# Second attention: scores from each head's own 32 rows, and outputs turned and divided in two parts

## The chip, the cores and the metric

The kernel runs on the eight cores of one Trainium2 chip. All cores run the same program on their own data: four sequences of 512 tokens, two cores to a sequence, each core with the queries of 256 tokens. The time is the device time of the slowest core in microseconds (us); lower is better.

Each core has five engines that work side by side and meet at semaphores: TensorE (PE, matmuls and transposes into PSUM), VectorE (DVE), ScalarE (ACT), GpSimd (POOL) and SyncE (SP, here only transfers). PSUM has eight banks of 512 floats in each of 128 partitions.

## What is computed

Two layers, each an attention and a feed-forward part, with a layer norm behind each. The change is in the second attention (`_L1_attn_ref`):

```python
xn = (X - mu) * jax.lax.rsqrt(var + EPS) * gamma + beta
q, k, v = jnp.split(xn @ W_in + b_in, 3, axis=-1)
q, k, v = (to_heads(q), to_heads(k), to_heads(v))    # 16 heads of 8 dimensions
q, k = (_rope(q), _rope(k))
scores = jnp.einsum('bhqd,bhkd->bhqk', q, k) / jnp.sqrt(jnp.float32(DH))
attn = jax.nn.softmax(scores, axis=-1)
ctx = jnp.einsum('bhqk,bhkd->bhqd', attn, v)
return ctx.transpose(0, 2, 1, 3).reshape(b, s, d) @ W_out + b_out + X
```

Behind it come a layer norm and a mixture of experts with a router.

## The kernel before

The program has four stages, one function each; every stage has one function for every engine, and what these write is the engine's program, in that order. There is no scheduler: the order is the order of the code, and a wait on a semaphore holds everything that stands behind it on its engine.

The second attention is `layer1_attention`, ordered by `Plan1`. The 16 heads are cut into W = 4 groups of J = 4. `M.Q1` and `M.K1` hold, for each group, 128 rows: head j of the group has rows 32j to 32j + 31. Of these, 24 rows carry the eight dimensions in parts of 16 bits (high times high, high times low, low times high), and row 32j + 31 carries the negative maximum of each query's scores (in Q1) and a one (in K1); the rest is zero. So one matmul over the 32 rows of a head gives scores with the maximum taken off.

A group passes through these steps:

1. `score_max` (L1143, "maxima matmuls"): scores with queries as rows, over 31 rows of a head, two heads at a time, into two PSUM banks; four such pairs in a group. VectorE reduces each pair to negative maxima (L1269) and counts `freed`. `turn_max` (L1152) transposes the maxima of the group, and VectorE adds them to the group's Q1 (L1275).
2. GpSimd makes four copies of Q1, `M.Q1m`, each with the rows of all heads but one set to zero (L1111), and counts `spread`. Between groups it cuts expert weights into halves of 16 bits (the `Cutter`, L155, L158, L161).
3. `score_t(k, j)` (L1163, "key-major scores"): two matmuls of 128 keys by 256 queries over all 128 rows of K1 and of the masked copy, into bank 4 + n % 3, where n counts head steps. It waits until the exponential three steps back has left the bank (`exp_done`) and, at a group's first half, for the copy.
4. ScalarE takes the exponential of each (L1241), 32 in all, into a ring of twelve.
5. `product(k)` (L1182): probabilities times V, eight matmuls in four column groups of 32, one for each head; a column of ones in V gives the softmax's denominator. The outputs of a group are taken out of PSUM by ScalarE (L1245), those of group 2 (`SPARE`) by VectorE (L1285).

`tensor` writes this order by hand: in each group three scores, the product of the half before, maxima matmuls of the next group, scores, the turn of the next maxima, a product, the last score.

Behind the last product, all on the path to the next stage: eight transposes of the outputs (L1225, four groups by two query tiles), the division by the denominators on VectorE (L1291 a reciprocal of 16 heads, L1292 a multiplication of 128 columns, for each query tile), five filler matmuls (L1136, `warm`, which compute nothing that is used), two transposes of the context (L1230), copies on ScalarE (L1257), the output projection (L1233), and the layer norm on VectorE. A head step is a score, its exponential and its part of a product.

Of the kernel before, what the change touches and what calls it, by code (L numbers as in the profile page):

```python
# [15 lines left out]
F16 = mybir.dt.float16  # L16
I32 = mybir.dt.int32
ALU = mybir.AluOpType
# [4 lines left out]
P = 128  # L23
# [5 lines left out]
SQ = S // CPB  # L29
# [1024 lines left out]


# [26 lines left out]
def layer1_attention(nc, M):  # L1082
# [11 lines left out]
    spread = sem("spread")  # L1094
# [8 lines left out]
    def gpsimd(pool):  # L1103
        cutter, per = Cutter(nc, pool, M), NCHUNK - M.cuts[4] // 3

        for g in range(W):
            pool.wait_ge(freed, A.place[("turn", g)] + 1)
            if g >= 2:
                pool.wait_ge(st_ready, J * A.SPG * (g - 1))
            for j in range(J):  # L1110
                nc.gpsimd.tensor_scalar(M.Q1m[:, J * (g % 2) + j, :], M.Q1[:, g, :], M.headrows[:, j:j + 1], 1.0, ALU.mult, ALU.mult)\  # L1111
                  .then_inc(spread, 1)
            cutter.steps(M.cuts[4] + 3 * (per * g // W), M.cuts[4] + 3 * (per * (g + 1) // W))

        pool.wait_ge(M.rstd_out, 1)
        for t in range(NQ):
            ins = nc.gpsimd.tensor_scalar(M.x[:, t, :], M.x[:, t, :], M.mv[:, t, 0:1], M.rstd[:, t:t + 1], ALU.subtract, ALU.mult)
        ins.then_inc(doubled, 1)
        pool.wait_ge(doubled, 1)
        own_x = M.x[:, 0:NQ, :]  # L1120
        nc.gpsimd.tensor_tensor(own_x, own_x, own_x, ALU.add).then_inc(doubled, 1)
        pool.wait_ge(doubled, 2)
        nc.gpsimd.tensor_tensor(own_x, own_x, M.bo[:].rearrange("p (o d) -> p o d", o=1).broadcast_to([P, NQ, D]),
                                ALU.add).then_inc(doubled, 1)

    def tensor(pe):
# [28 lines left out]
        def score_t(k, j):  # L1155
# [4 lines left out]
            if first == 0:  # L1160
                pe.wait_ge(spread, J * g + j + 1)
            for i in range(2):
                mm = pe.matmul(PS[:, 4 + n % 3, i * SQ:(i + 1) * SQ], M.K1[:, g, (first + i) * P:(first + i + 1) * P],  # L1163
                               M.Q1m[:, J * (g % 2) + j, :], start=True, stop=True)
# [36 lines left out]
        for g in range(W):  # L1201
# [15 lines left out]
            emit(uses[4:])  # L1217
        product(K - 1)


        pe.wait_ge(spare_out, 1)
        pe.wait_ge(o_out, W - 1)
        for t in range(NQ):
            for w in range(W):
                mm = pe.transpose(PS[:, t, w * P:(w + 1) * P], M.o1[:, w, t * P:(t + 1) * P], M.ident[:])  # L1225
            mm.then_inc(oT, 1)
        warm(7, M.fill["l1_divide"])
        for t in range(NQ):
            pe.wait_ge(cx, t + 1)
            pe.transpose(PS[:, 2 + t, 0:P], M.cx[:, t, :], M.ident[:]).then_inc(cxT, 1)  # L1230
# [5 lines left out]
    def scalar(act):  # L1236
# [18 lines left out]
        for t in range(NQ):  # L1255
            act.wait_ge(cxT, t + 1)
            nc.scalar.activation(M.cxT[:, t, :], PS[:, 2 + t, 0:P], ACT.Copy).then_inc(cxT_c, 1)  # L1257
# [4 lines left out]
    def vector(dve):  # L1262
# [25 lines left out]
        for t in range(NQ):  # L1288
            dve.wait_ge(oT, t + 1)
            heads = PS[:, t, :].rearrange("p (h e) -> p h e", e=32)  # L1290
            link(nc.vector.reciprocal(M.rden[:, t, :], heads[:, :, DH1]))  # L1291
            nc.vector.tensor_tensor(M.cx[:, t, :].rearrange("p (h e) -> p h e", e=DH1), heads[:, :, 0:DH1],  # L1292
                                    over(M.rden[:, t, :], DH1), ALU.mult).then_inc(cx, 1)
# [275 lines left out]
def build(nc, I, out):  # L1569
    M = Memory()  # L1570
    M.I, M.out = I, out
    with ExitStack() as ctx:
# [60 lines left out]
        def halves(c):  # L1633
            if c < NPAT:
# [11 lines left out]
        M.rT, M.tri, M.headrows = qs.take([NE]), qs.take([NE * NE]), qs.take([4])  # L1646
# [9 lines left out]
                 (M.gb1, I["gb1"]), (M.Wo1, I["Wo1"]), (M.rT, I["rT"]), (M.tri, I["tri"]), (M.headrows, I["headrows"]),  # L1656
# [29 lines left out]
        M.Q1m = t1.take([2 * 4, SQ], F16)  # L1686
# [123 lines left out]
```

## Time and profile before

| What | Before |
|---|---|
| median of three runs | 243.25 us (242.49 to 246.11) |
| the profiled execution | 244.43 us |
| its span (core 7, the slowest) | 242.8 us |
| spans of the eight cores | 237.5 to 242.8 us |
| PE busy | 201.4 us (83%) |
| DVE, ACT, POOL busy | 151.9, 147.1, 109.9 us |
| second attention in core 7's span | from 168 to 206 us |

The busy share is an average over stages with different limits. What a change in one stage is worth is read from that stage: from the chain that ended last there, and from the idle time of the engine that the others wait for. Matmuls are pipelined: a duration in the trace includes the way through the array, so the distance between two starts tells more than a duration. "x2" in a row are instructions merged; "[0.26 <-POOL ...]" is idle time ahead of a row and what ended it. Times are counted from the start of the span.

### The profile page before, as it was taken

How to read it: one execution, taken by the hardware profiler on the slowest of the kernel's cores; microseconds unless marked ns; L12 is line 12 of the kernel's file. 1: busy time of each engine (PE TensorE's matmuls, PEld its weight loads, DVE VectorE, ACT ScalarE, POOL GpSimd, SP SyncE). 2: the span in 40 equal slices, each digit the busy share in tenths (PEclk: the TensorE clock that was granted, in tenths of full speed). 3: DMA queues.
4: the chain of work that ended last, by engine and by line, in shares of the span. 5: the costliest groups of instructions: out<-in, count | busy, mean ns of one | idle time of the engine just before them, and what ended most of it. 6: DMA issues, size and time to landing. Idle time of an engine off the chain costs nothing.

```text
span 242.8 us, 4765 instructions; the slowest of 8 cores (237.5 to 242.8 us)
## 1 busy us (share of the span) xinstructions
PE 201.4 (83%) x1354; PEld 105.8 (44%) x1354; DVE 151.9 (63%) x309; ACT 147.1 (61%) x342; POOL 109.9 (45%) x145
## 2 busy tenths in 40 slices
PE   6859679889789769889988975998889888899961
PEld 2222244333344335584542522453233334578951
DVE  0434759889987977175361566554987503389883
ACT  2337749998997993204763564410077773799990
POOL 1035556899999972833417070123176790000000
PEclk9967758999999999999999999899999999999999
DMA  5796731001010169861001111004100000000000
GB/s 132 191 241 149 227 120 45 3 5 39 1 46 0 45 142 308 225 192 43 1 1 47 43 43 46 0 0 145 41 1 1 3 3 0 0 3 1 4 0 22
DMA packets 18264, 15.54 MB, mean 64 GB/s; under 512 B 2880, under 2 KB 15168, under 8 KB 18240
## 3 DMA queue, kind: packets, MB, share of 16 engines
q1 hardware_dynamic: 17520, 14.66, 22.4%
q10 hardware_dynamic: 720, 0.59, 0.8%
q8 instruction: 11, 0.18, 0.3%
q14 instruction: 13, 0.11, 0.2%
HBM read 11.38 MB, written 0.13 MB: 47 GB/s over the span
## 4 chain that ended last, share of the span: by engine, by line
PE 42%; DVE 15%; issue 14%; POOL 14%; ACT 9%; DMA 3%; ACTq 1%; DVEq 1%; POOLq 0%; SPq 0%
POOL exp_ring L332 5%; POOL exp_ring L330 5%; PE PS L436 5%; PE PS L1182 3%; PE PS L392 3%; PE PS L1163 3%; DVE turned L1269 3%; PE PS L405 3%; PE PS L417 2%; DMA k_stack<-qk_parts 2%; ACT exp_ring L1415 2%; PE PS L837 2%; ACT exp_ring L1404 2%; DVE turned L190 1%; PE PS L396 1%
## 5 line engine op out<-in xcount | busy, mean ns | idle before, releaser
L661 DVE TENSOR_REDUCE neg_max<-PS 128x2 f32<-128x1024 f32 x32 | 38.0, 1213 | 7.9 <-PE PS L405 7.9
L332 POOL TENSOR_TENSOR exp_ring<-exp_ring 128x512 f32<-128x512 f32 x21 | 27.9, 1329 | 3.4 <-POOL exp_ring L330 0.5
L1241 ACT ACTIVATE exp_ring<-PS 128x512 f32<-128x512 f32 x32 | 17.1, 608 | 17.3 <-PE PS L1163 17.1
L405 PE MATMUL PS<-k_stack,q_stack 96*128 96x512 f16 x64 | 21.7, 434 | 7.0 <-ACT exp_ring L574 4.0
L417 PE MATMUL PS<-ident,exp_ring 128*128 128x128 f32 x128 | 21.0, 288 | 6.1 <-POOL exp_ring L332 4.0
L573 ACT ACTIVATE exp_ring<-PS,neg_max 128x512 f32<-128x512 f32 x32 | 22.4, 699 | 5.2 <-DVE neg_max L661 5.1
L417 PEld LDWEIGHTS PS<-ident,exp_ring 128*128 128x128 f32 x128 | 15.0, 147 | 19.5 <-issue 18.3
L436 PE MATMUL PS<-warm 128*128 128x512 f16 x72 | 21.5, 413 | 1.9 <-DVE warm L684 1.9
L271 ACT ACTIVATE turned<-PS 128x512 f32<-128x512 f32 x27 | 16.4, 609 | 10.6 <-PE PS L417 10.5
L1269 DVE TENSOR_REDUCE turned<-PS 128x2 f32<-128x1024 f32 x16 | 18.8, 1220 | 6.2 <-PE PS L1143 6.2
L574 ACT ACTIVATE exp_ring<-PS,neg_max 128x512 f32<-128x512 f32 x32 | 22.5, 702 | 0.0
L161 POOL TENSOR_TENSOR expert_halves<-w_stage,expert_halves 128x512 f16<-128x512 f32 x18 | 21.0, 1166 | 1.9
L155 POOL TENSOR_SCALAR expert_halves<-w_stage 128x512 f16<-128x512 f32 x18 | 11.1, 616 | 23.3 <-DVE qk_parts L1005 6.2
L330 POOL TENSOR_SCALAR exp_ring<-exp_ring,cc 128x512 f32<-128x512 f32 x21 | 14.9, 710 | 10.2 <-DVE cc L673 10.2
L837 PE MATMUL PS<-warm 128*128 128x512 f16 x74 | 19.3, 392 | 0.0
L405 PEld LDWEIGHTS PS<-k_stack,q_stack 96*128 96x128 f16 x64 | 5.4, 108 | 24.9 <-issue 24.2
L1375 PE MATMUL PS<-expert_halves,exp_ring 128*128 128x128 f16 x72 | 12.9, 219 | 2.3 <-DVE exp_ring L1501 2.3
L1501 DVE SCALAR_TENSOR_TENSOR exp_ring<-turned,exp_ring 128x512 f16<-128x512 f32 x18 | 12.3, 688 | 2.4 <-ACT exp_ring L1415 2.2
L429 PE MATMUL PS<-turned,V 128*64 128x512 f32 x48 | 12.9, 616 | 1.0 <-DVE rms L709 1.0
L158 POOL TENSOR_SCALAR w_stage<-w_stage 128x512 f32<-128x512 f32 x20 | 12.5, 627 | 2.4 <-POOL expert_halves L155 2.0
L1377 PE MATMUL PS<-expert_halves,exp_ring 128*128 128x128 f16 x72 | 12.9, 219 | 0.0
L1376 PE MATMUL PS<-expert_halves,exp_ring 128*128 128x128 f16 x72 | 12.9, 219 | 0.0
(240 smaller groups left out, 443.7 us busy)
## 6 DMA issues: line engine op xcount, KB each, us to landing
w_stage<-in_fcT SPq DMA_DIRECT2D x8, 256.0 KB, 2.8
k_stack<-in_piwT SPq DMA_DIRECT2D x1, 2048.0 KB, 10.4
w_stage<-in_prT SPq DMA_DIRECT2D x8, 256.0 KB, 2.9
k_stack<-qk_parts SPq DMA_DIRECT2D x7, 128.0 KB, 4.7
q_stack<-o_squared SPq DMA_DIRECT2D x6, 128.0 KB, 2.3
k_stack<-o_squared SPq DMA_DIRECT2D x6, 128.0 KB, 2.3
q_stack<-qk_parts SPq DMA_DIRECT2D x5, 128.0 KB, 4.8
w_stage<-in_patT SPq DMA_DIRECT2D x2, 256.0 KB, 6.0
```

The source lines that it names most:

```text
L161: nc.gpsimd.tensor_tensor(lo, w, hi, ALU.subtract).then_inc(M.cut, 1)
L330: nc.gpsimd.tensor_scalar(c, c, M.cc[:, n % 8:n % 8 + 1], 1.0, ALU.mult, ALU.mult).then_inc(weighed, 1)
L332: nc.gpsimd.tensor_tensor(a, a, c, ALU.add).then_inc(joined[1], 1)
L405: mm = pe.matmul(PS[:, bank + half, :], stack(M.Qs, g, 2 * j + half)[:, qt * P:(qt + 1) * P], stack(M.Ks, g, 2 * j + half), start=True, st ...
L417: mm = pe.transpose(PS[:, 6, kt * P:(kt + 1) * P], M.Pr[:, 2 * n % PRING, kt * P:(kt + 1) * P], M.ident[:])
L436: pe.matmul(PS[:, 7, :], M.warm[:, 0:P], M.warm[:], start=True, stop=True)
L573: nc.scalar.activation(out[0], PS[:, bank, :], ACT.Exp, bias=neg[0], accum_out=M.s1[:, qt, 2 * g + j:2 * g + j + 1])
L574: nc.scalar.activation(out[1], PS[:, bank + 1, :], ACT.Exp, bias=neg[1], accum_out=M.s2[:, n % 8:n % 8 + 1]).then_inc(exp_done, 1)
L661: nc.vector.tensor_reduce(M.nm0[:, n % 4, :], PS[:, bank:bank + 2, :], AX.X, ALU.max, negate=True).then_inc(maxed, 1)
L837: pe.matmul(PS[:, bank, :], M.warm[:, 0:P], M.warm[:], start=True, stop=True)
L1241: nc.scalar.activation(M.Pr[:, n % RING, :], PS[:, 4 + n % 3, :], ACT.Exp, scale=A.scale).then_inc(exp_done, 1)
L1269: nc.vector.tensor_reduce(cols, PS[:, bank:bank + 2, :], AX.X, ALU.max, negate=True).then_inc(freed, 1)
```

## The change

It has two parts, both in `layer1_attention`.

**Scores.** The masked copies, GpSimd's loop over groups, the semaphore `spread`, the table `headrows` with its load, and the tile `M.Q1m` are gone. `score_t` multiplies the 32 rows of head j in K1 with the same 32 rows of Q1. Only the first score of a group waits, for VectorE's addition of the group's maxima (`freed`). GpSimd cuts its four remaining weight chunks in one go.

**Outputs.** The transposes of groups 0 to 2 stand ahead of the last product on TensorE, into the banks that the last maxima have left (`turned_bank`), and VectorE divides these 12 heads (`divide(0, W - 1, 0)`). Behind the last product TensorE waits for the last output and for both divisions, transposes group 3 alone, and VectorE divides its four heads. The context is transposed into other banks (`spare_bank`).

```diff
     def gpsimd(pool):
-        cutter, per = Cutter(nc, pool, M), NCHUNK - M.cuts[4] // 3
-
-        for g in range(W):
-            pool.wait_ge(freed, A.place[("turn", g)] + 1)
-            if g >= 2:
-                pool.wait_ge(st_ready, J * A.SPG * (g - 1))
-            for j in range(J):
-                nc.gpsimd.tensor_scalar(M.Q1m[:, J * (g % 2) + j, :], M.Q1[:, g, :], M.headrows[:, j:j + 1], 1.0, ALU.mult, ALU.mult)\
-                  .then_inc(spread, 1)
-            cutter.steps(M.cuts[4] + 3 * (per * g // W), M.cuts[4] + 3 * (per * (g + 1) // W))
+        Cutter(nc, pool, M).steps(M.cuts[4], 3 * NCHUNK)
...
             if n >= 3:
                 pe.wait_ge(exp_done, n - 2)
-            if first == 0:
-                pe.wait_ge(spread, J * g + j + 1)
+            if first == 0 and j == 0:
+                pe.wait_ge(freed, A.place[("turn", g)] + 1)
             for i in range(2):
-                mm = pe.matmul(PS[:, 4 + n % 3, i * SQ:(i + 1) * SQ], M.K1[:, g, (first + i) * P:(first + i + 1) * P],
-                               M.Q1m[:, J * (g % 2) + j, :], start=True, stop=True)
+                mm = pe.matmul(PS[:, 4 + n % 3, i * SQ:(i + 1) * SQ], rows(M.K1, g, j, 32)[:, (first + i) * P:(first + i + 1) * P],
+                               rows(M.Q1, g, j, 32), start=True, stop=True)
...
+        def turn_outputs(first, last):
+            for t in range(NQ):
+                for w in range(first, last):
+                    mm = pe.transpose(PS[:, A.turned_bank(t), w * P:(w + 1) * P], M.o1[:, w, t * P:(t + 1) * P], M.ident[:])
+                mm.then_inc(oT, 1)
+
+        pe.wait_ge(freed, len(A.order))
+        pe.wait_ge(o_out, SPARE)
+        pe.wait_ge(spare_out, 1)
+        turn_outputs(0, W - 1)
         product(K - 1)
-
-
-        pe.wait_ge(spare_out, 1)
         pe.wait_ge(o_out, W - 1)
-        for t in range(NQ):
-            for w in range(W):
-                mm = pe.transpose(PS[:, t, w * P:(w + 1) * P], M.o1[:, w, t * P:(t + 1) * P], M.ident[:])
-            mm.then_inc(oT, 1)
+        pe.wait_ge(cx, NQ)
+        turn_outputs(W - 1, W)
         warm(7, M.fill["l1_divide"])
         for t in range(NQ):
-            pe.wait_ge(cx, t + 1)
-            pe.transpose(PS[:, 2 + t, 0:P], M.cx[:, t, :], M.ident[:]).then_inc(cxT, 1)
+            pe.wait_ge(cx, NQ + t + 1)
+            pe.transpose(PS[:, A.spare_bank(t), 0:P], M.cx[:, t, :], M.ident[:]).then_inc(cxT, 1)
...
         link = Links(dve, own)
-        for t in range(NQ):
-            dve.wait_ge(oT, t + 1)
-            heads = PS[:, t, :].rearrange("p (h e) -> p h e", e=32)
-            link(nc.vector.reciprocal(M.rden[:, t, :], heads[:, :, DH1]))
-            nc.vector.tensor_tensor(M.cx[:, t, :].rearrange("p (h e) -> p h e", e=DH1), heads[:, :, 0:DH1],
-                                    over(M.rden[:, t, :], DH1), ALU.mult).then_inc(cx, 1)
+
+        def divide(first, last, before):
+
+            own_heads, own_dims = slice(J * first, J * last), slice(J * first * DH1, J * last * DH1)
+            for t in range(NQ):
+                dve.wait_ge(oT, before + t + 1)
+                heads = PS[:, A.turned_bank(t), :].rearrange("p (h e) -> p h e", e=32)[:, own_heads, :]
+                link(nc.vector.reciprocal(M.rden[:, t, own_heads], heads[:, :, DH1]))
+                nc.vector.tensor_tensor(M.cx[:, t, own_dims].rearrange("p (h e) -> p h e", e=DH1), heads[:, :, 0:DH1],
+                                        over(M.rden[:, t, own_heads], DH1), ALU.mult).then_inc(cx, 1)
+
+        divide(0, W - 1, 0)
+        divide(W - 1, W, NQ)
```

The order on TensorE at the end of the second attention, before: the last score, the last product (32 columns by 256), eight transposes of outputs, five fillers, two transposes of the context, the projection.

```order
L1163 MATMUL PS<-turned,k_stack 128x256 x2
L1182 MATMUL PS<-exp_ring,V 32x256 x8
L1225 MATMUL PS<-ident,turned 128x128 x8
L1136 MATMUL PS<-warm 128x512 x5
L1230 MATMUL PS<-ident,turned 128x128 x2
L1233 MATMUL PS<-q_stack,turned 128x128 x2
```

The same place in the changed program; its scores read Q1 itself, which lies in the tile named qk_parts.

```order
L1159 MATMUL PS<-qk_parts,k_stack 128x256 x2
L1218 MATMUL PS<-ident,turned 128x128 x6
L1178 MATMUL PS<-exp_ring,V 32x256 x8
L1218 MATMUL PS<-ident,turned 128x128 x2
L1132 MATMUL PS<-warm 128x512 x5
L1232 MATMUL PS<-ident,turned 128x128 x2
L1235 MATMUL PS<-q_stack,turned 128x128 x2
```

Six of the eight transposes have moved ahead of the last product; the fillers stand where they stood, behind the last transpose.

The order on GpSimd through the second attention, before, from its first masked copies on: four copies, one weight chunk (three instructions), and so on.

```order
L1111 TENSOR_SCALAR turned<-qk_parts,q_stack 128x256 x4
L155 TENSOR_SCALAR expert_halves<-w_stage 128x512
L158 TENSOR_SCALAR w_stage<-w_stage 128x512
L161 TENSOR_TENSOR expert_halves<-w_stage,expert_halves 128x512
L1111 TENSOR_SCALAR turned<-qk_parts,q_stack 128x256 x4
```

The same place in the changed program, the last chunk and what follows it, the doubling of the residual.

```order
L155 TENSOR_SCALAR expert_halves<-w_stage 128x512
L158 TENSOR_SCALAR w_stage<-w_stage 128x512
L161 TENSOR_TENSOR expert_halves<-w_stage,expert_halves 128x512
L1113 TENSOR_SCALAR x_tokens<-x_tokens,mv,rstd 128x128 x2
L1117 TENSOR_TENSOR x_tokens<-x_tokens 128x256
L1119 TENSOR_TENSOR x_tokens<-x_tokens,q_stack 128x256
```

The copies are gone, and nothing that TensorE's scores wait for is left on GpSimd.

## Rows read from the trace of the kernel before

**Rows 1.** Spans and mean granted clocks: the slowest core.
```profile
core 7: 242.8 us, clock 0.958
```
**Rows 2.** Chain of work that ended last, 174 to 206 us: share by line.
```profile
by line: PE PS L1182 24.8%; PE PS L1163 23.9%; issue 10.4%; DVE turned L1269 9.2%; PE PS L1143 8.4%; PE PS L1136 5.7%; ACT exp_ring L1241 3.8%; PE PS L1225 3.3%; PE PS L1152 2.6%; DVE stats L1065 1.6%; POOL turned L1111 1.5%; DVE x_tokens L
```
**Rows 3.** Who waited for whom, 176 to 202 us: waiter, releaser, total, times, longest.
```profile
ACT exp_ring L1241 <- PE PS L1163: 17.1, 9, 11.4
```
**Rows 4.** ScalarE's timeline: start, duration, line, operation, output<-input, count, idle before.
```profile
176.54 3.54 ACT L1241 ACTIVATE exp_ring<-PS 128x512 f32<-128x512 f32 x7 [11.36 <-PE PS L1163]
180.92 0.60 ACT L1241 ACTIVATE exp_ring<-PS 128x512 f32<-128x512 f32 x1 [0.84 <-PE PS L1163]
...
187.50 2.29 ACT L1241 ACTIVATE exp_ring<-PS 128x512 f32<-128x512 f32 x4 [0.70 <-PE PS L1163]
...
193.99 2.07 ACT L1241 ACTIVATE exp_ring<-PS 128x512 f32<-128x512 f32 x4 [0.73 <-PE PS L1163]
...
199.29 0.60 ACT L1241 ACTIVATE exp_ring<-PS 128x512 f32<-128x512 f32 x1 [0.53 <-PE PS L1163]
201.16 0.39 ACT L1245 ACTIVATE turned<-PS 128x256 f32<-128x256 f32 x1 [1.27 <-PE PS L1182]
```
**Rows 5.** VectorE's timeline, the maxima of group 1 added to its queries.
```profile
180.21 0.41 DVE L1275 TENSOR_TENSOR qk_parts<-qk_parts,PS 128x256 f16<-128x256 f16 x1
```
**Rows 6.** GpSimd's timeline at the boundary from group 0 to group 1.
```profile
180.80 1.84 POOL L1111 TENSOR_SCALAR turned<-qk_parts,q_stack 128x256 f16<-128x256 f16 x4 [1.28 <-DVE qk_parts L1275]
```
**Rows 7.** TensorE's timeline at both boundaries, a third transpose and a third score.
```profile
180.76 0.40 PE L1143 MATMUL PS<-k_stack,qk_parts 31*128 31x512 f16 x4
181.42 1.29 PE L1163 MATMUL PS<-turned,k_stack 128*128 128x256 f16 x6 [0.26 <-POOL turned L1111]
...
183.64 0.39 PE L1143 MATMUL PS<-k_stack,qk_parts 31*128 31x512 f16 x2
183.96 0.83 PE L1163 MATMUL PS<-turned,k_stack 128*128 128x256 f16 x6
...
187.69 1.29 PE L1163 MATMUL PS<-turned,k_stack 128*128 128x256 f16 x6
...
191.89 0.41 PE L1152 MATMUL PS<-ident,turned 128*128 128x128 f32 x2 [0.83 <-DVE turned L1269]
...
194.84 0.38 PE L1163 MATMUL PS<-turned,k_stack 128*128 128x256 f16 x2 [0.32 <-ACT exp_ring L1241]
```
**Rows 8.** TensorE's timeline: last score, then turned outputs, fillers, turned context.
```profile
198.75 0.39 PE L1163 MATMUL PS<-turned,k_stack 128*128 128x256 f16 x2
...
201.69 1.06 PE L1225 MATMUL PS<-ident,turned 128*128 128x128 f32 x8 [0.63 <-ACT turned L1245]
202.59 1.24 PE L1136 MATMUL PS<-warm 128*128 128x512 f16 x5
203.67 0.41 PE L1230 MATMUL PS<-ident,turned 128*128 128x128 f32 x2
```
**Rows 9.** VectorE's timeline: the division, and two short operations later.
```profile
202.42 0.26 DVE L1291 RECIPROCAL turned<-PS 128x16 f32<-128x16 f32 x1 [5.64 <-PE PS L1225]
202.78 0.29 DVE L1292 TENSOR_TENSOR turned<-PS,turned 128x128 f32<-128x128 f32 x1
...
206.97 0.17 DVE L1077 RECIPROCAL rx<-std 128x2 f32<-128x2 f32 x1 [0.49 <-ACT std L1073]
...
210.91 0.17 DVE L1457 TENSOR_TENSOR turned<-PS,turned 128x16 f32<-128x16 f32 x1
```
**Rows 10.** Groups by line, 176 to 202 us: count, busy us, mean ns, idle before.
```profile
L1163 PEld LDWEIGHTS PS<-turned,k_stack 128*128 128x128 f16 x64 | 4.5, 96 | 8.5 <-issue 8.1
```
**Rows 11.** TensorE's timeline, 199.06 to 199.20 us only: starts of the last product.
```profile
199.07 0.43 PE L1182 MATMUL PS<-exp_ring,V 128*32 128x256 f32 x3
```
**Rows 12.** Stretches: width, busy time and count by engine, granted TensorE clock, DMA.
```profile
149.00:152.00 3.00, 1.40 (x25) 0.95 (x26) 0.56 (x3) 0.28 (x1) 0.52 (x1) 0.78 0.00 0
...
194.00:200.00 6.00, 5.14 (x59) 2.28 (x58) 0.42 (x1) 4.73 (x9) 5.44 (x8) 1.00 0.01 3
```

More of the change, by code:

```diff
@@ L1053, in out_bank, with turned_bank, spare_bank @@
         return 2 - self.bank(("turn", self.W - 1)) if g == self.SPARE else 7
+    def turned_bank(self, t):
+        return self.bank(("turn", self.W - 1)) + t
+    def spare_bank(self, t):
+        return self.out_bank(self.SPARE) + t
 class Norm:
@@ L1093, in layer1_attention @@
     doubled, oT, cx, cxT, cxT_c, y, own = (sem(n) for n in ("doubled", "oT", "cx", "cxT", "cxT_c", "y", "own"))
-    spread = sem("spread")
     norm = Norm(nc, M, NQ, sem("var"), sem("std"))
@@ L1256, in scalar @@
             act.wait_ge(cxT, t + 1)
-            nc.scalar.activation(M.cxT[:, t, :], PS[:, 2 + t, 0:P], ACT.Copy).then_inc(cxT_c, 1)
+            nc.scalar.activation(M.cxT[:, t, :], PS[:, A.spare_bank(t), 0:P], ACT.Copy).then_inc(cxT_c, 1)
         norm.roots(act)
@@ L1645, in build @@
         M.bqk, M.bv, M.bo, M.gb1 = qs.take([4]), qs.take([D]), qs.take([D]), qs.take([2])
-        M.rT, M.tri, M.headrows = qs.take([NE]), qs.take([NE * NE]), qs.take([4])
+        M.rT, M.tri = qs.take([NE]), qs.take([NE * NE])
         parts = Arena(qk[:].rearrange("p a b c d -> p (a b c d)").bitcast(F32))
@@ L1655, in build @@
                  (M.sin, I["sin"]), (M.bqk, I["bqk"]), (M.bv, I["bv"].broadcast_to([P, D])), (M.bo, I["bo"].broadcast_to([P, D])),
-                 (M.gb1, I["gb1"]), (M.Wo1, I["Wo1"]), (M.rT, I["rT"]), (M.tri, I["tri"]), (M.headrows, I["headrows"]),
+                 (M.gb1, I["gb1"]), (M.Wo1, I["Wo1"]), (M.rT, I["rT"]), (M.tri, I["tri"]),
                  (M.Q1[3::4, :, :], I["qband"].rearrange("r (w t) -> r w t", w=4)),
@@ L1685, in build @@
         M.negm = t1.take([2 * NQ, P]).rearrange("p (b q) c -> p b q c", q=NQ)
-        M.Q1m = t1.take([2 * 4, SQ], F16)
         att1 = layer1_attention(nc, M)
@@ L1790 @@
         "sfcT": laid(row("L1_ffn_shared_fc").T), "sprT": laid(row("L1_ffn_shared_proj").T),
-        "ident": np.eye(P, dtype=np.float32), "eps": np.full((P, 1), EPS_LN, np.float32), "headmean": headmean, "sel4": sel4, "headrows": headrows,
+        "ident": np.eye(P, dtype=np.float32), "eps": np.full((P, 1), EPS_LN, np.float32), "headmean": headmean, "sel4": sel4,
         "tie": np.triu(np.full((P, P), TIE, np.float32), 1), "qband": np.zeros((32, 4 * SQ), np.float16), "kband": kband,
```

1 line of the change is left out of this document (removed).

## The prediction

> **What bounds the kernel now.** I read the spans of the cores first. Core 7 is the slowest with 242.8 us [rows 1]; the profiled execution took 244.43 us, so 1.63 us lie around its span, and the median of the three runs shown is 243.25 us. The change touches one stage, the second attention, which lies at 168 to 206 us of that span. Next I read the chain of work that ended last, cut to this stage [rows 2]: TensorE's lines lead it (L1182, products of probabilities and V, and L1163, key-major scores), VectorE's maxima (L1269) and GpSimd's copies (L1111) are short links, and ScalarE's exponentials (L1241) hold under 4%. The waits say the same [rows 3]: ScalarE waited 17.1 us for L1163, of which 11.4 us are the time before its first exponential, so 5.7 us lie inside the stage. ScalarE's timeline shows where [rows 4]: seven exponentials take 3.54 us, that is (3.54 - 0.60) / 6 = 0.49 us from one to the next, and then come gaps, each ended by a score. So the stage is worth as much as scores arrive sooner. Behind the last exponential (199.29 us) stands a serial tail: last product, output taken at 201.16 us, eight transposes, the division, five fillers, transposes of the context [rows 4].
>
> **Part 1: the scores.** At the boundary from group 0 to group 1 VectorE adds the maxima until 180.21 + 0.41 = 180.62 us [rows 5]; GpSimd starts the four masked copies at 180.80 us, (1.84 - 0.48) / 3 = 0.45 us apart [rows 6], and each score waits for its copy: three scores from 181.42 us, the third 1.29 - 0.38 = 0.91 us later at 182.33 us [rows 7]. The changed scores read Q1 itself, so three things go: the copies, the wait for them, and (new) the turn of the matrix from 31-row tiles to the whole array between maxima and scores. I follow the third score, since the product of the group before is queued right behind it and everything later behind that product.
> - First boundary. The third score then needs only its bank, which the exponential at 180.92 us frees. A score follows the end of an exponential by 0.15 us: the one at 193.99 us ends at 194.59, and with two waits in a row the score comes at 194.84; with one wait I take 0.10 less. That gives 180.92 + 0.60 + 0.15 = 181.67 us instead of 182.33: **0.66 us**. The first score is not the limit: the maxima matmuls start at 180.76 us and stream about 0.22 us (five fillers of the same 512 columns take 203.67 - 202.59 = 1.08 us [rows 8]), so it goes at 180.98.
> - Maxima matmuls at 183.64 us, then scores at 183.96: 0.32 us apart, 0.22 us stream and 0.10 us of turning. The next score is of the same row group as one of the maxima, so it waits for the stream and saves the **0.10 us**. From here ScalarE, products and maxima move together by 0.76 us.
> - Second boundary, the same pattern: scores at 187.69 us, the third at 187.69 + 0.91 = 188.60. Its bank comes free 0.75 us behind the exponential of 187.50 us, moved to 186.74: 187.49 us, a gain of 1.11 in all, so **0.35 us** more, and **0.10 us** more at the next maxima. Total 1.21.
> - The transpose at 191.89 us waits for VectorE's last maxima, whose matmuls moved by 1.11 us. The score behind it now has to turn the matrix from the whole array to row tiles: **0.10 us back**. Total 1.11.
> - Third boundary: no first-score wait (the copy was ready), but the score at 194.84 us had two waits in a row, of which one goes: 0.10 us; with rounding **1.14 us** in all at the last exponential.
>
> The two halves of a score share a row group and stay in series, 0.11 us each as now, so a score alone is not faster; that four row groups can run at once is shown by the maxima, four matmuls in 0.40 us where one takes 0.39 [rows 7]. No row shows scores that do so. Bounds: if scores and maxima never overlap and turn as before, the two 0.10 us at maxima go and 0.94 us is left; below that lies rival 1; if every saving of a turn (about eight of 0.10 us) survives, 1.9 us. I take 1.14, because the waits that make most of it are read from rows.
>
> A rule speaks against this part. The trace shows ScalarE, which empties the scores, idle for 5.7 us inside the stage [rows 3], so its own pace is not the limit now. The Trainium skill (TensorEngine Tiling (Array Packing), PSUM Bottleneck) warns that tiles speed up TensorE and not the engines that empty PSUM. By that rule part 1 would be worth nothing and the whole change 0.65 us; by the waits it is worth 1.14 us. I go by the waits and keep the other as rival 5.
>
> GpSimd's side costs nothing: 16 copies of 0.48 us vanish and its four weight chunks run straight on, earlier; whoever waits for them waits behind 208 us. If that cover were gone it would only be better covered. The dropped table is one small transfer of twenty before 150 us; I cost it at nothing, and it can only shorten the queue.
>
> **Part 2: the tail.** Before, eight transposes (201.69 us, 0.11 us apart) follow the last output, and five fillers then hold TensorE until the context can be turned at 203.67 us [rows 8]. Now six of the eight stand ahead of the last product. Let e be the start of the last exponential. Its score lies at e - 0.54 (198.75 us [rows 8] against 199.29), ends its 0.22 us at e - 0.32, the turn to the whole array ends at e - 0.22, six transposes take 0.14 + 5 x 0.11 = 0.69 us, and a turn of 0.10 us lets the product start at e + 0.57. The last head's part cannot start before e + 0.60 + 0.15 = e + 0.75. So the six are hidden with 0.18 us to spare. Queued behind the new wait for two divisions are only the two last transposes and the fillers; the divisions end near e + 1.7 (two pairs of 0.36 + 0.29 us [rows 9], from the third transpose at e + 0.4 on), the last output is out at e + 2.26 (201.16 + 0.39 - 199.29), so this wait hides too. Behind the output stand two transposes instead of eight, from e + 2.40 on (201.69): 6 x 0.11 = **0.65 us** less before the fillers, which end at e + 2.40 + 0.25 + 1.08 = e + 3.73 instead of e + 4.38 (203.67). For that to count, the last two divisions must be ready: 128x4 and 128x32 instead of 128x16 and 128x128. No row has these shapes; from below the 128x2 reciprocal and the 128x16 operation at 0.17 us each, from above the old 0.26 and 0.29 us, with 0.10 us between the two of a pair [rows 9]. From e + 2.76 on (first transpose 0.30 us, then a semaphore) two pairs of 0.44 us end at e + 3.64 and, with 0.15 us, let the second context turn go at e + 3.79, as the fillers do; two pairs of 0.65 us let it go at e + 4.2 instead of e + 4.5, 0.3 us of gain. The shapes are nearest to the lower rows, so I take 0.65.
>
> **Sum.** 1.14 + 0.65 = 1.8 us. Against its own time 244.43 - 1.8 = 242.6 us; against the median of the runs shown, 243.25 - 1.8 = **241.5 us**.
>
> **The rivals.**
> 1. The scores get longer. Their two halves load two sets of weights into one row group, 96 ns each [rows 10]. If the second load no longer hides under the first half's stream, the score ahead of each product is 0.10 us longer; ten such places on the path (eight products, two exponentials that wait for a late score) take 1.0 us of the 1.14, and 0.8 us in all are left: 242.5 us. For it: no row has a 32-row score. Against it: the halves now lie 0.11 us apart although they too load into the same rows.
> 2. Slower than before: the last product. If its column groups run one after another, the three first heads take 12 x 0.216 = 2.59 us from e + 0.57, the last head starts at e + 3.16 instead of e + 0.75, 2.4 us later, and the sum is 0.6 us worse than before: 243.9 us. It decides against the change from 1.8 us of delay on. Against it: the last product starts in three column groups within 0.14 us [rows 11], although in program order four records of the first head stand ahead of the second head's. The Trainium skill (TensorE: Matmul & The Clock Gate, The mechanism) calls matmuls strictly first in, first out, which would make this rival the forecast; the row differs, and the measurement decides.
> 3. The clock. It read 1.00 at the end of the stage, and 0.78 on average, so in part the lower level of 1.2 GHz, from 149 to 152 us, where TensorE was busy 1.40 us of 3.00 [rows 12]. Scores on a quarter of the rows and no wait between them leave TensorE less busy. At half clock a product (0.87 us) and two scores (0.43 us) of a cycle of (199.29 - 193.99) / 2 = 2.65 us cost 1.3 us more: one such cycle leaves 242.8 us, all eight cost 10 us and end near 252 us. Against it: TensorE is busy 5.14 of 6.00 us now, mostly with products, which stay.
> 4. More than the sum: every turn's saving survives (1.9 us), and the maxima, which VectorE paces, come a little sooner as well: 2.6 to 3.0 us, 240.4 us.
> 5. ScalarE's own pace is the limit, so part 1 gives nothing: 0.65 us, 242.6 us. Against it: its 5.7 us of waiting inside the stage.
>
> **How the numbers follow.** Forecast 0.64, rival 1 0.14, rival 2 0.05, rival 3 0.08, rival 4 0.07, rival 5 0.02. Two per cent (4.9 us) is about what a measurement of this kernel can tell from no change. Only a far larger gain than rival 4's (0.03) or most of rival 3's cycles (0.04) leave that band; 0.93 stays within. The range reaches from rival 4 with half a microsecond of spread, 239.9 us, to rival 1 and one cycle of rival 3 with the same, 243.1 us; the forecast's own is 240.6 to 242.3 us.
>
> **What would show it.** In the changed profile: no GpSimd work between VectorE's addition of maxima and the first score, which starts within 0.35 us of the addition's end; third scores at the two boundaries about 0.7 and 1.1 us sooner; the last exponential near 198.2 us; three starts of the last product ahead of that exponential's end and the fourth 0.15 us behind it; context turned near 201.9 us; clock 1.00 throughout. Wrong would be: gaps of ScalarE at the boundaries as long as now, a last product that starts late, or a lower clock between 176 and 200 us.

## The result, and the profile after

The changed kernel takes 248.33 us (median of 5 runs, 245.38 to 253.43) where the kernel before takes 243.25 us (median of 5 runs beside it). The ratio is taken over fast runs of both kernels alone (the chip also has a slower state, to which two of the changed kernel's five runs were counted), and so it lies under the 1.021 of the medians: 1.0148, with a 95% interval from 1.0087 to 1.0209. The changed kernel is slower by 1.5%, and its median lies 5.2 us above the upper end of the predicted range. The profiled execution is the longest of the five, 253.43 us, because of its core 3; the rows below are therefore mostly those of core 7, and the lengths those of all eight.

The cores of the changed kernel (span, mean granted clock), the slowest and the one that is followed here:

```profile
core 3: 251.9 us, clock 0.896
core 7: 241.0 us, clock 0.958
```

The cores reach this stage at different times, from 170.6 us on core 7 to 178.0 us on core 3, so spans say little about it. I compare two lengths on each core: the stage, from the start of its first exponential to the start of its last, and the tail, from there to the first transpose of the context. Before, they are 22.75 and 4.38 us on all eight cores (core 7: 176.54 to 199.29 [rows 4], then 203.67 [rows 8]). After, the stage is 25.81 to 30.24 us and the tail 3.82 to 5.33 us. The sum went from 27.13 to 31.76 us in the mean of this execution's eight cores, 4.63 us more, and the medians lie 5.08 us apart. Behind it nothing changed: from that transpose to the end of its span core 7 takes 242.8 - 203.67 = 39.1 us before and 241.0 - 201.94 = 39.1 us after.

The page's second part shows what happened there. The granted clock of TensorE on core 3, in 40 slices of its span:

```profile
PEclk9979779999999859999999995999756558999999
```

From the 29th slice on the clock lies at 0.5 to 0.7 for five slices, and that is the second attention. On core 7, the stretches of the stage (columns as in [rows 12]: width, busy time and count by engine, granted clock, DMA):

```profile
168.00:172.00 4.00, 2.83 (x21) 0.93 (x20) 3.68 (x5) 1.37 (x3) 3.54 (x6) 1.00 0.01 4
172.00:176.00 4.00, 3.88 (x30) 1.41 (x31) 2.48 (x3) 2.17 (x5) 3.56 (x6) 0.60 0.01 2
176.00:180.00 4.00, 2.94 (x39) 1.27 (x33) 3.29 (x3) 2.83 (x7) 0.62 (x1) 0.97 0.00 0
180.00:186.00 6.00, 4.35 (x56) 2.00 (x56) 5.13 (x6) 4.44 (x11) 0.00 (x0) 1.00 0.01 4
186.00:189.00 3.00, 2.57 (x20) 1.00 (x20) 0.59 (x2) 1.66 (x4) 0.00 (x0) 0.58 0.00 0
189.00:193.00 4.00, 2.85 (x38) 0.92 (x30) 0.42 (x1) 2.32 (x5) 0.00 (x0) 0.89 0.00 0
193.00:200.00 7.00, 6.33 (x42) 2.65 (x42) 0.98 (x4) 2.43 (x6) 0.00 (x0) 0.52 0.01 2
```

Before, the clock read 1.00 at the end of the stage [rows 12], and no core's trace has a stretch at the lower level between its first and last exponential. Now every core has one or more, 1.2 GHz instead of 2.4 GHz. They begin at two places in the main: one to two microseconds behind the first exponential (seven cores), and some 14 to 18 us behind it (all but core 1); cores 4 and 7 get the clock back after the second and lose it once more 22.6 us behind it. On core 7 that second place is where TensorE has waited 1.38 us for VectorE's last maxima.

TensorE's timeline on core 7 shows the price in its own instructions:

```profile
180.86 1.07 PE L1178 MATMUL PS<-exp_ring,V 128*32 128x256 f32 x16
181.86 0.28 PE L1159 MATMUL PS<-qk_parts,k_stack 32*128 32x256 f16 x1
...
183.14 0.38 PE L1159 MATMUL PS<-qk_parts,k_stack 32*128 32x256 f16 x2 [0.54 <-ACT exp_ring L1243]
...
184.45 0.39 PE L1139 MATMUL PS<-k_stack,qk_parts 31*128 31x512 f16 x2
184.46 0.59 PE L1159 MATMUL PS<-qk_parts,k_stack 32*128 32x256 f16 x6
186.43 0.65 PE L1148 MATMUL PS<-ident,turned 128*128 128x128 f32 x2 [1.38 <-DVE turned L1271]
187.01 0.60 PE L1159 MATMUL PS<-qk_parts,k_stack 32*128 32x256 f16 x2
187.54 1.93 PE L1178 MATMUL PS<-exp_ring,V 128*32 128x256 f32 x16
...
193.99 1.93 PE L1178 MATMUL PS<-exp_ring,V 128*32 128x256 f32 x16
195.86 0.60 PE L1159 MATMUL PS<-qk_parts,k_stack 32*128 32x256 f16 x2
196.39 1.54 PE L1218 MATMUL PS<-ident,turned 128*128 128x128 f32 x6
197.86 1.96 PE L1178 MATMUL PS<-exp_ring,V 128*32 128x256 f32 x16
```

A product (eight matmuls, two records each) takes 1.07 us at full clock and 1.93 us at half. The six transposes that were put ahead of the last product stand in the last slow stretch. ScalarE's timeline shows the result: its gaps, each ended by a score, are up to 2.32 us. Before, the longest inside the stage was 0.98 us:

```profile
184.45 0.60 ACT L1241 ACTIVATE exp_ring<-PS 128x512 f32<-128x512 f32 x1 [0.98 <-PE PS L1163]
```

After:

```profile
176.49 2.06 ACT L1243 ACTIVATE exp_ring<-PS 128x512 f32<-128x512 f32 x4 [2.32 <-PE PS L1159]
...
190.15 2.06 ACT L1243 ACTIVATE exp_ring<-PS 128x512 f32<-128x512 f32 x4 [1.79 <-PE PS L1159]
...
196.61 0.60 ACT L1243 ACTIVATE exp_ring<-PS 128x512 f32<-128x512 f32 x1 [1.80 <-PE PS L1159]
```

So the time went where rival 3 put it. What the two traces do not tell is which part of the change lets the clock fall. Three theories: **A**, the scores read 32 rows of the array instead of 128; **B**, not the rows but the timing, since waits are gone and TensorE idles at other places; **C**, the new tail, with its transposes ahead of the last product.

### The profile page after: what moved, and what is told of

The parts are those of the page before. It is cut to its first block, busy times and chain, and to the rows that moved or that the text cites. A ratio compares the mean times of both kernels' runs of the same rounds, so it can differ in the third digit from the quotient of the medians.

```text
span 251.9 us, 4741 instructions; the slowest of 8 cores (241.0 to 251.9 us)
## 1 busy us (share of the span) xinstructions
PE 206.5 (82%) x1354; PEld 106.2 (42%) x1354; DVE 152.1 (60%) x313; ACT 146.5 (58%) x342; POOL 103.1 (41%) x129
## 4 chain that ended last, share of the span: by engine, by line
PE 40%; issue 14%; DVE 13%; POOL 13%; ACT 11%; DMA 4%; SPq 1%; ACTq 1%; DVEq 0%; POOLq 0%
POOL exp_ring L332 5%; PE PS L1178 5%; POOL exp_ring L330 5%; PE PS L837 4%; PE PS L1159 3%; DVE turned L1271 3%; ACT exp_ring L1424 3%; ACT exp_ring L1413 3%; PE PS L392 3%; PE PS L436 3%; PE PS L417 2%; PE PS L429 2%; DMA k_stack<-qk_parts 2%; DMA x_transposed<-in_xT 2%; DVE turned L190 1%
## 5 line engine op out<-in xcount | busy, mean ns | idle before, releaser
L405 PE MATMUL PS<-k_stack,q_stack 96*128 96x512 f16 x64 | 19.4, 392 | 6.3 <-ACT exp_ring L574 4.0
L436 PE MATMUL PS<-warm 128*128 128x512 f16 x72 | 21.3, 410 | 1.9 <-DVE warm L684 1.9
L837 PE MATMUL PS<-warm 128*128 128x512 f16 x74 | 20.8, 417 | 0.0
L429 PE MATMUL PS<-turned,V 128*64 128x512 f32 x48 | 14.9, 701 | 1.0 <-DVE rms L709 1.0
L405 PEld LDWEIGHTS PS<-k_stack,q_stack 96*128 96x128 f16 x64 | 4.9, 103 | 23.9 <-issue 23.2
L1384 PE MATMUL PS<-expert_halves,exp_ring 128*128 128x128 f16 x72 | 12.9, 219 | 2.3 <-DVE exp_ring L1510 2.3
L1159 PE MATMUL PS<-qk_parts,k_stack 32*128 32x256 f16 x64 | 11.3, 367 | 3.8 <-ACT exp_ring L1243 3.7
L1178 PE MATMUL PS<-exp_ring,V 128*32 128x256 f32 x128 | 13.9, 576 | 0.0
L392 PE MATMUL PS<-x_transposed,Wqk 128*128 128x512 f32 x16 | 9.4, 720 | 5.1 <-DVE o_squared L655 2.2
```

The lines of the kernel that those rows point to most:

```text
L405: mm = pe.matmul(PS[:, bank + half, :], stack(M.Qs, g, 2 * j + half)[:, qt * P:(qt + 1) * P], stack(M.Ks, g, 2 * j + half), start=True, st ...
L436: pe.matmul(PS[:, 7, :], M.warm[:, 0:P], M.warm[:], start=True, stop=True)
L837: pe.matmul(PS[:, bank, :], M.warm[:, 0:P], M.warm[:], start=True, stop=True)
L1178: mm = pe.matmul(PS[32 * j:32 * j + 32, A.out_bank(g), 0:SQ], M.V[:, kt, 32 * h:32 * h + 32], M.Pr[:, (J * k + j) % RING, i * SQ:(i + 1) * ...
```

## The experiments

All stage and tail lengths below are worked out as above, from each core's own timeline. They, and the counts of cores, are those of one profiled execution of each kernel. A time stands where a kernel had too few runs for a ratio to the kernel before.

| Kernel | stage, us, by core | cores at half clock in it | time (us) or ratio |
|---|---|---|---|
| before | 22.75 on all | 0 | 243.25 |
| changed | 25.81 to 30.24 | 8 | 248.33, ratio 1.0148 |
| tail alone (e1) | 22.75 on all | 0 | ratio 0.9967 |
| scores alone (e6) | 23.1 to 27.3 | 8 | 246.85 |
| changed, waits kept (e7) | 25.3 to 30.5 | 8 | 251.26 |
| 128-row fillers (e3) | 22.41 on six, 23.5 on two | 2 | ratio 0.9975 |
| 32-row fillers (e4) | 21.76 on two, 25.9 to 32.0 on six | 6 | ratio 1.0132 |
| half masked (e10) | 22.03 on four, 24.8 to 25.7 on four | 4 | 244.91 |
| masked keys (e5, e9) | 21.95 on all | 0 | ratio 0.9829, then 0.9934 |
| masked keys, 3 fillers (e8) | 21.95 on all | 0 | 242.22, 241.83 |

### The tail alone

The changed kernel with the scores of before:

```diff
-                mm = pe.matmul(PS[:, 4 + n % 3, i * SQ:(i + 1) * SQ], rows(M.K1, g, j, 32)[:, (first + i) * P:(first + i + 1) * P],
-                               rows(M.Q1, g, j, 32), start=True, stop=True)
+                mm = pe.matmul(PS[:, 4 + n % 3, i * SQ:(i + 1) * SQ], M.K1[:, g, (first + i) * P:(first + i + 1) * P],
+                               M.Q1m[:, J * (g % 2) + j, :], start=True, stop=True)
```

> The kernel before with the changed tail alone: six of the eight output transposes ahead of the last product, divisions in two parts; scores with masked copies and their waits as before. Theory A (the 32-row scores are what lets TensorE's clock fall): granted clock 1.00 through the second attention on all cores, and the tail term alone, about 0.65 us faster than before. Theory B (TensorE idles more because the waits for the copies are gone): the same. Theory C (the moved transposes): the clock falls here too and the time is 3 us or more above before.

The ratio is 0.9967 (0.9898 to 1.0036). The stage is 22.75 us on all cores, the tail 3.82 us instead of 4.38, and the clock of core 7 from 172 to 200 us is 1.00:

```profile
172.00:200.00 28.00, 24.48 (x234) 10.97 (x235) 15.94 (x23) 18.73 (x36) 19.70 (x32) 1.00 0.01 2
```

Theory C falls. The tail does what it should, 0.56 us; the ratio by itself does not tell this kernel from the one before.

### The scores alone

The other half: the changed scores, with L1215 to L1302 of the changed kernel put back to the one turn and the one division of before.

> The changed scores (32 rows, no copies, no waits for copies) with the tail of before, the other half of the first run's cut. Theory A (the scores over 32 rows let TensorE's clock fall): the clock falls to half in the second attention on most cores, as with the whole change; the stage from its first exponential's start to its last one's is 25 to 30 us (22.75 before), and the time is that of the change plus the 0.56 us that its tail saved, about 249 us. Theory C (the transposes of the tail do it), already against the first run: no fall, about 242.3 us.

The clock falls on all eight cores: on two of them briefly (stages of 23.1 and 23.2 us), on six for longer (25.2 to 27.3 us). Core 7, in the same stretch as above:

```profile
172.00:200.00 28.00, 22.63 (x207) 8.40 (x206) 12.92 (x14) 16.85 (x34) 5.06 (x7) 0.72 0.01 2
```

The time is 246.85 us, one run, less than the 249 expected; the six stages are where they were expected. The scores alone let the clock fall.

### Rows or waits

The whole change, but GpSimd makes the masked copies as before, which nobody reads, and TensorE waits for each as before:

```diff
-            if first == 0 and j == 0:
-                pe.wait_ge(freed, A.place[("turn", g)] + 1)
+            if first == 0:
+                pe.wait_ge(spread, J * g + j + 1)
             for i in range(2):
                 mm = pe.matmul(PS[:, 4 + n % 3, i * SQ:(i + 1) * SQ], rows(M.K1, g, j, 32)[:, (first + i) * P:(first + i + 1) * P],
```

> The whole change, but GpSimd makes the masked copies as before (nobody reads them) and TensorE waits for them as before; the scores still read 32 rows. Theory A (the rows of the operands): the clock falls on most cores all the same, stage 25 us or more, about 248 to 250 us. Theory B (it is the waits and idle stretches that the change moved, not the rows): the clock stays at full speed, the stage is that of before, 22.7 us, and the time about 242.5 us.

With the waits and the copies of before, the clock falls on all eight cores, in this execution for longer than without the waits (four stages of 29.5 to 30.5 us). The time is 251.26 us, 250.70 in the profiled execution, above the 248 to 250 expected. Core 7:

```profile
172.00:200.00 28.00, 22.78 (x199) 8.31 (x199) 13.30 (x14) 17.00 (x34) 18.26 (x29) 0.72 0.01 2
```

The tail is excluded by the run above, so what is left of the change is the rows that the scores read, with all that follows from them on TensorE. Theory B falls in this form, that the missing waits do it.

### Fillers over the whole array, and over 32 rows

Two kernels that fill TensorE's idle places in the stage with matmuls that compute nothing used: four at each of six places, over 128 rows in the first and over 32 rows in the second. Both write into a bank that holds outputs too, and so spoil these, and both wait once more for an output to be taken; the work and its order are otherwise those of the changed kernel.

```diff
+        def keep(count):
+            for _ in range(count):
+                pe.matmul(PS[:, 7, SQ:2 * SQ], M.warm[:, 0:P], M.warm[:, 0:SQ], start=True, stop=True)
```

```diff
-                pe.matmul(PS[:, 7, SQ:2 * SQ], M.warm[:, 0:P], M.warm[:, 0:SQ], start=True, stop=True)
+                pe.matmul(PS[:, 7, SQ:2 * SQ], M.warm[0:32, 0:P], M.warm[0:32, 0:SQ], start=True, stop=True)
```

> The changed kernel with 24 filler matmuls over the whole array (128 rows, 256 columns, result unused), four at a time at six places of the second attention where TensorE waits for an exponential. Theory A: clock 1.00 in the second attention, or one short fall on few cores; 0.5 to 1.5 us faster than before, since the fillers cost some of the 1.8 us forecast. Theory B: the same, as TensorE is busier. Theory C: clock as in the changed kernel, about 248 us.

> The same 24 fillers at the same places, but over 32 rows of the array only. TensorE is busy about as long as with whole-array fillers. Theory A: the clock falls as in the changed kernel, on most cores, 247 to 250 us. Theory B: the clock comes back as with whole-array fillers, 241.7 to 242.8 us.

Over the whole array the ratio is 0.9975 (0.9905 to 1.0045): six cores keep the clock and two lose it briefly, 6.8 us at half clock over eight cores, where the change alone has 132 us (from 1 us ahead of each stage to 3 us behind it). Over 32 rows the ratio is 1.0132 (1.0016 to 1.0248), and six cores lose the clock, 123 us in all. On core 7 of both kernels, TensorE's transpose of the last maxima comes behind the same idle time of 1.38 us; with 128-row fillers it runs at full clock, with 32-row fillers at half:

```profile
189.79 0.41 PE L1148 MATMUL PS<-ident,turned 128*128 128x128 f32 x2 [1.38 <-DVE turned L1284]
```

```profile
190.29 0.66 PE L1148 MATMUL PS<-ident,turned 128*128 128x128 f32 x2 [1.38 <-DVE turned L1284]
```

The rows that the fillers read are the whole difference between the two programs. That speaks for theory A, and against a form of B that goes by this idle time alone. It does not part the rows from the time that TensorE is busy, as 32-row fillers run beside scores in other row groups. The expectation that TensorE would be busy about as long missed: in the 14 us from the first exponential on, it is busy 12.79 us with 128-row fillers (core 7) and 11.82 us with 32-row fillers (core 2, which keeps the clock):

```profile
174.76:188.76 14.00, 12.79 (x140) 5.94 (x140) 11.71 (x12) 10.30 (x21) 5.40 (x8) 1.00 0.01 2
```

```profile
173.67:187.67 14.00, 11.82 (x140) 5.81 (x140) 12.22 (x12) 10.84 (x23) 5.40 (x8) 1.00 0.01 2
```

### Masked keys: the whole array without the wait

If the rows are the cause, the gain of the change can be had without it. K1 is ready long before the maxima, the queries are not. So GpSimd masks the keys, sixteen copies, and the scores multiply them with the unmasked Q1 over all 128 rows. The tail is the new one.

```diff
+        for g in range(W):
+            for j in range(J):
+                nc.gpsimd.tensor_scalar(M.K1m[:, J * g + j, :], M.K1[:, g, :], M.headrows[:, j:j + 1], 1.0, ALU.mult, ALU.mult)\
+                  .then_inc(spread, 1)
...
-                mm = pe.matmul(PS[:, 4 + n % 3, i * SQ:(i + 1) * SQ], rows(M.K1, g, j, 32)[:, (first + i) * P:(first + i + 1) * P],
-                               rows(M.Q1, g, j, 32), start=True, stop=True)
+                mm = pe.matmul(PS[:, 4 + n % 3, i * SQ:(i + 1) * SQ], M.K1m[:, J * g + j, (first + i) * P:(first + i + 1) * P],
+                               M.Q1[:, g, :], start=True, stop=True)
```

> The changed kernel, but scores over the whole array again: GpSimd makes 16 copies of the keys (each with the rows of all heads but one set to zero) before the maxima are known, so no score waits for GpSimd after the maxima. Theory A: clock 1.00 in the second attention; the forecast of 1.1 us in the scores (a little less, as the turn of the array stays) and 0.65 us in the tail, 241.5 to 242 us. Theory B: with no waits for copies the clock falls here too, 247 us or more.

The ratio is 0.9829 (0.9718 to 0.994). No core loses the clock in the stage, which is 21.95 us on all, and the tail is 3.82 us. Core 7 from 172 to 200 us:

```profile
172.00:200.00 28.00, 24.20 (x236) 11.26 (x235) 16.89 (x22) 18.34 (x36) 18.51 (x26) 1.00 0.01 2
```

On GpSimd the copies of a group (2.7 us) lie far ahead of their use: the last four are done at 183.17 + 2.69 = 185.86 us, and the scores of their group come behind the maxima added at 190.29 us.

```profile
183.17 2.69 POOL L1115 TENSOR_SCALAR turned<-k_stack,q_stack 128x512 f16<-128x512 f16 x4
```

and VectorE's addition of the last maxima:

```profile
190.29 0.42 DVE L1287 TENSOR_TENSOR qk_parts<-qk_parts,PS 128x256 f16<-128x256 f16 x1 [0.77 <-PE PS L1156]
```

The interval was wide, so the same kernel ran once more in more rounds:

> The masked-keys kernel once more, in more rounds on another chip. Theory A: TensorE's clock stays at full speed through the second attention on all cores, the stage is 21.95 us (22.75 before) and the context is turned 0.56 us sooner, so 1.36 us are gone from each core: 241.9 us beside 243.25, a ratio of 0.994 to the kernel before. The ratio of 0.983 that the first run gave would then be 0.011 too low by scatter. Were the ratio above 1, something outside the stage would give the 1.36 us back.

The ratio is 0.9934 (0.9891 to 0.9977), with stages of 21.94 to 21.96 us and tails of 3.82 us on all cores. This version is faster than both kernels: 0.7% under the kernel before, with an interval clear of 1, and further under the changed one. With it the comparison of rows and waits is complete: scores over 128 rows keep the clock with the waits for copies (the tail alone) and without them, scores over 32 rows lose it with these waits and without them.

### Half of the groups

To see the clock fall and stay in one kernel: masked keys for groups 0 and 1, 32 rows for groups 2 and 3.

```diff
+                if g < 2:
+                    mm = pe.matmul(PS[:, 4 + n % 3, i * SQ:(i + 1) * SQ], M.K1m[:, J * g + j, keys], M.Q1[:, g, :],
+                                   start=True, stop=True)
+                else:
+                    mm = pe.matmul(PS[:, 4 + n % 3, i * SQ:(i + 1) * SQ], rows(M.K1, g, j, 32)[:, keys], rows(M.Q1, g, j, 32),
+                                   start=True, stop=True)
```

> The masked-keys kernel, but groups 2 and 3 take their scores from 32 rows as the change does; groups 0 and 1 read all 128 rows of masked keys. Theory A: no fall while groups 0 and 1 are under way (about the first 11 us after the first exponential); the clock falls, if at all, only behind that, with at most half of the change's loss: 0 to 4 us over the masked-keys kernel. Were the missing masked queries or the tail the cause, neither half would show a fall.

No core loses the clock during groups 0 and 1. Four of eight lose it behind them, some 15 us after the first exponential; these stages are 24.8 to 25.7 us, 2.9 to 3.7 us over masked keys, and the other four are 22.03 us. The time is 244.91 us, one run. Core 7, up to its wait for the last maxima, in it, and behind it:

```profile
170.00:186.00 16.00, 14.32 (x138) 6.10 (x137) 13.63 (x15) 10.31 (x21) 15.07 (x22) 1.00 0.01 3
186.00:188.00 2.00, 0.92 (x8) 0.51 (x12) 1.23 (x2) 1.75 (x5) 1.85 (x3) 0.95 0.00 0
188.00:200.00 12.00, 10.13 (x80) 3.72 (x76) 1.19 (x6) 5.41 (x10) 1.03 (x2) 0.50 0.00 1
```

The 22.03 us also say what 32 rows are worth in two groups where the clock holds: nothing over masked keys (21.95 us).

**Rows or busy time.** That scores over 32 rows bring the fall is shown. How they do it is less clear, since they also shorten the time that TensorE is busy. In the first 14 us from the first exponential, on cores that keep the clock that long, it is busy 13.1 us with masked keys, 13.0 before, 12.8 with 128-row fillers, 12.4 half masked, 11.8 with 32-row fillers, 11.8 with waits kept and 11.0 (of 13.9) in the changed kernel; the cores that lose the clock in the stage are 0, 0, 2, 4, 6, 8 and 8. By this order busy time alone could be the cause as well. Against that stands the earlier of the two places. In the 5 us that end 2 us behind the first exponential, core 7 reads before, with masked keys and with waits kept:

```profile
173.54:178.54 5.00, 4.12 (x24) 1.54 (x23) 4.68 (x5) 2.00 (x5) 3.22 (x7) 1.00 0.02 3
```

```profile
172.23:177.23 5.00, 4.09 (x24) 1.61 (x23) 4.68 (x5) 2.00 (x5) 4.69 (x8) 1.00 0.02 3
```

```profile
168.98:173.98 5.00, 4.04 (x27) 1.58 (x25) 4.68 (x5) 2.00 (x5) 3.11 (x7) 1.00 0.01 3
```

TensorE is busy 4.12, 4.09 and 4.04 us, nearly the same. Yet the third kernel loses the clock here on seven of eight cores, 1.5 to 3.5 us behind the first exponential, and the other two on none. With 32-row fillers four cores lose it here, after less busy time (3.94 us on core 7). No run holds TensorE's busy time fixed through the whole stage while the rows change, so for the later place the two stay unparted.

### What ends the tail

The forecast let the fillers and the second division end together. With two fillers less on top of masked keys (`l1_divide=3` for 5):

> The masked-keys kernel with three instead of five filling transposes between the outputs' last turn and the context's. The forecast counted the fillers as ending together with the second division. If that holds, two fillers less (0.5 us of them) bring only what the fillers overhang the division, 0.05 to 0.1 us, and the context is still turned 3.75 to 3.8 us after the last exponential's start. If the fillers alone set that end, the context is turned 0.5 us sooner. Either way within 0.3% of the masked-keys kernel in time.

The first transpose of the context starts 0.30 us sooner, 201.36 - 197.84 = 3.52 us behind the last exponential instead of 3.82, which is more than the 0.05 to 0.1 us expected. But the pair ends no sooner. With five fillers, first ScalarE's last exponential and the output, then TensorE:

```profile
197.18 0.60 ACT L1253 ACTIVATE exp_ring<-PS 128x512 f32<-128x512 f32 x1 [0.53 <-PE PS L1169]
199.04 0.38 ACT L1257 ACTIVATE turned<-PS 128x256 f32<-128x256 f32 x1 [1.26 <-PE PS L1188]
```

```profile
197.61 1.33 PE L1188 MATMUL PS<-exp_ring,V 128*32 128x256 f32 x16
199.67 0.41 PE L1228 MATMUL PS<-ident,turned 128*128 128x128 f32 x2 [0.73 <-ACT turned L1257]
199.92 1.24 PE L1140 MATMUL PS<-warm 128*128 128x512 f16 x5
201.00 0.40 PE L1242 MATMUL PS<-ident,turned 128*128 128x128 f32 x2
```

and TensorE with three (there the last exponential starts at 197.84 us):

```profile
200.58 0.81 PE L1140 MATMUL PS<-warm 128*128 128x512 f16 x3
201.36 0.70 PE L1242 MATMUL PS<-ident,turned 128*128 128x128 f32 x2
```

and its last division on VectorE:

```profile
201.42 0.19 DVE L1308 TENSOR_TENSOR turned<-PS,turned 128x32 f32<-128x32 f32 x1
```

201.00 + 0.40 - 197.18 and 201.36 + 0.70 - 197.84 are both 4.22 us: with three fillers the second transpose waits for the second division, which ends at 201.61 us and sets the end of the pair. The fillers held the first transpose alone. The times, 242.22 and 241.83 us, don't tell the two kernels apart.

## Why the prediction was wrong

**The step that failed** is the argument against rival 3: "TensorE is busy 5.14 of 6.00 us now, mostly with products, which stay". It took the busy time of the kernel before for that of the changed one, and counted on the products. The products stayed, and the clock fell all the same, on all eight cores of the profiled execution. What went is the scores' share: TensorE is busy 11.0 of 13.9 us behind the first exponential where it was busy 13.0 of 14.0 us. The runs show that scores over 32 rows bring the fall, with the copies' waits and without them; that it is the rows themselves and not only the busy time is supported at the earlier place and open at the later one. Rival 3 had a chance of 0.08, and the range took in a single one of its slow cycles.

**The price of that rival held.** It gave 1.3 us for each cycle of 2.65 us at half clock, and from 242.8 to 252 us; the measured 248.33 lies inside. On core 3, TensorE ran 25.6 us of the stage at half clock, from its stretches:

```profile
178.00:192.00 14.00, 12.36 (x92) 4.50 (x95) 8.85 (x9) 7.92 (x16) 5.34 (x8) 0.54 0.01 2
192.00:196.00 4.00, 2.78 (x36) 1.15 (x29) 3.04 (x3) 2.65 (x6) 0.00 (x0) 0.91 0.00 0
196.00:208.00 12.00, 9.53 (x71) 2.88 (x71) 1.30 (x3) 6.01 (x13) 0.00 (x0) 0.50 0.00 1
```

Width times (1 - clock) times 2 is 12.9 + 0.7 + 12.0 = 25.6 us. Its stage is 30.24 - 21.95 = 8.3 us longer than that of masked keys, so as an estimate, with masked keys for the same stage at full clock, these 25.6 us did the work of 17.3 us, and 8.3 / 17.3 x 2.65 is 1.27 us for a cycle.

**Part 1 at full clock** was not measured as forecast, since no core of the changed kernel kept the clock through the stage. Two kernels come near its 1.14 us. Masked keys bring 22.75 - 21.95 = 0.80 us: the queries' copies and their wait go, the turns of the matrix stay. The forecast's lower bound without the saved turns was 0.94. The two cores of the 32-row fillers that kept the clock show 0.99 us, with the fillers in their way. The signs it named are there: where core 7 ran at full clock, VectorE's addition ends at 181.31 + 0.41 = 181.72 us and the first score starts at 181.86, 0.14 us behind it, with no GpSimd work between (before: 180.62 and 181.42 [rows 5, 7]).

```profile
181.31 0.41 DVE L1277 TENSOR_TENSOR qk_parts<-qk_parts,PS 128x256 f16<-128x256 f16 x1
```

**Part 2** was right in its mechanism: 0.56 us where 0.65 was forecast. Six transposes hide, the output is taken 199.04 - 197.18 = 1.86 us behind the last exponential's start as before (201.16 - 199.29 = 1.87). The missing 0.09 us stand between output and transposes: the first of these comes 2.49 us behind the last exponential, not 2.40, and TensorE is idle 0.73 us ahead of it instead of 0.63 [rows 8]. It has two waits in a row there now, which I take for the cause; no run takes one away.

**Rival 1** (longer scores) is refuted: at full clock the two halves of one score take 0.38 us at 183.14, as the halves over 128 rows did [rows 7]. The forecast let three scores in different row groups take as long as before; they run side by side, six halves in 0.59 us at 184.46 where they took 0.83 [rows 7].

**Rival 2** (column groups one after another) is refuted too: with masked keys the last product's sixteen records take 1.33 us and start 0.43 us behind the last exponential's start, and the output comes no later than before. The rule that would have made it the forecast, strictly first in, first out (the Trainium skill, TensorE: Matmul & The Clock Gate, The mechanism), again differs from the rows, and the measurement decides.

**Rival 4** (more than the sum) was not seen: the two cores that kept the clock with 32-row fillers gain 0.99 us in the stage and 0.56 us in the tail.

**Rival 5** (ScalarE's own pace) is refuted: ScalarE's stage is 0.80 us shorter with masked keys on every core, and 0.99 us shorter on two cores with 32-row scores. The rule behind it (the Trainium skill, TensorEngine Tiling (Array Packing), PSUM Bottleneck) is that tiles do not speed up the engines that empty PSUM; by these times ScalarE's emptying was not the limit here.

What stays open, besides rows and busy time at the later place: why, with one and the same program, some cores lose the clock and others keep it, or lose it for nearly the whole stage. The cores enter the stage at different moments, and no run here sets that moment.

## What to carry to other kernels

Before a matmul is cut to fewer rows to save a copy, look at the granted clock of its stage and price the stage at half clock; the busy share that TensorE had before is no cover, since the cut lowers it too, and here 32 rows in place of 128 cost up to 8 us of a stage of 22 us. First look for the operand that is ready early: masking the keys instead of the queries gave the gain of the missing wait (0.80 us) and kept the clock at 1.00. And when a kernel gets slower, compare one stage's length on all cores, at their own times: the spans mixed the cause with the cores' different starts.

## What was not expected

The same program kept or lost the clock core by core: four of eight with half of the groups on 32 rows, two of eight with 128-row fillers. Putting the waits of before back did not help: in the profiled execution four cores had stages of 29.5 to 30.5 us, where the change alone had one; one execution of each does not show that the waits made it worse. And row groups ran side by side across functions: with a 31-row maxima matmul at 184.45 us on core 7, six score halves start from 184.46 on, where the prediction had the next score wait for the maxima to stream.
